# Norms over time taken in one piece ahead of the sequence groups of a token-embedding, attention and expert kernel

**Profiler page.** One profiled execution on the slowest core, in us unless ns is written; L12 is line 12 of the kernel. 1 busy time (PEld: TensorE's weight loads), 2 busy tenths in 40 slices (PEclk: granted clock), 3 DMA queues, 4 the chain that ended last, 5 costly groups with the idle time before them and its releaser, 6 DMA issues.

```text
span 747.4 us, 29103 instructions
## 1 busy us (share of the span) xinstructions
PE 695.1 (93%) x9847; PEld 517.1 (69%) x9847; DVE 628.6 (84%) x2072; ACT 480.5 (64%) x1155; POOL 314.8 (42%) x627
## 2 busy tenths in 40 slices
PE   2599999999999999999997899999999999999997
PEld 2366776777767777767765677777777777777775
DVE  2568888888888888888865699999999999999987
ACT  0077778778778777777786455555565555655552
POOL 1224454454454444544565344434444344444420
PEclk9999999999999999999999799999999999999999
DMA  5312122211122211122000000000000000000001
GB/s 120 87 52 57 50 50 57 51 50 48 55 50 49 57 52 49 53 55 49 3 1 2 2 16 15 14 8 13 14 14 14 14 7 14 14 14 14 8 17 23
DMA packets 45283, 24.91 MB, mean 33 GB/s; under 512 B 23874, under 2 KB 41154, under 8 KB 45250
## 3 DMA queue, kind: packets, MB, share of 16 engines
q1 hardware_dynamic: 42914, 23.93, 13.0%
q10 hardware_dynamic: 2336, 0.54, 0.4%
HBM read 20.11 MB, written 4.36 MB: 33 GB/s over the span
## 4 chain that ended last, share of the span: by engine, by line
PE 46%; issue 29%; POOL 16%; DVE 4%; ACT 2%; POOLq 1%; SPq 1%; DMA 1%; DVEq 0%
PE psO L650 18%; PE psT L631 8%; PE psS L631 8%; POOL heads L334 5%; PE psM L513 4%; POOL attn L338 4%; POOL resid L342 3%; PE psM L662 3%; PE psM L501 2%; ACT prob L701 1%; PE psM L659 1%; DVE xn L1045 1%; POOL rstd L394 1%; POOL var L391 1%; POOL rn L377 1%
## 5 line engine op out<-in xcount | busy, mean ns | idle before, releaser
L701 ACT ACTIVATE prob<-psS,nmax 128x128 f32<-128x128 f32 x512 | 141.0, 375 | 27.6 <-DVE nmax L846 27.5
L650 PEld LDWEIGHTS psO<-w_sb,hT 128*64 128x64 f32 x4096 | 130.5, 138 | 40.4 <-issue 25.8
L650 PE MATMUL psO<-w_sb,hT 128*64 128x64 f32 x4096 | 148.0, 226 | 0.3 <-DVE prod L927 0.3
L774 ACT ACTIVATE hT<-psT,b_sb 128x512 f32<-128x512 f32 x128 | 87.2, 682 | 83.2 <-PE psT L631 83.2
L774 ACT ACTIVATE hT<-psS,b_sb 128x512 f32<-128x512 f32 x128 | 81.0, 684 | 57.9 <-PE psS L631 57.9
L846 DVE TENSOR_REDUCE nmax<-psS 128x4 f32<-128x512 f32 x128 | 86.7, 680 | 13.5 <-PE psS L467 12.4
L937 DVE TENSOR_REDUCE yout<-prod 128x64 f32<-128x576 f32 x128 | 95.7, 748 | 1.4
L709 ACT COPY probT<-psT 128x512 f32<-128x512 f32 x128 | 79.2, 620 | 26.3 <-PE psT L476 26.3
L489 PE MATMUL psO<-u,probT 128*64 128x65 f32 x2048 | 86.7, 227 | 7.0 <-ACT probT L709 5.6
L927 DVE TENSOR_TENSOR prod<-psO,wfull 128x512 f32<-128x512 f32 x128 | 87.8, 686 | 3.5 <-PE psO L650 3.5
L489 PEld LDWEIGHTS psO<-u,probT 128*64 128x64 f32 x2048 | 70.9, 138 | 26.2 <-issue 12.5
(11 more groups left out here) (132 smaller groups left out, 1313.5 us busy)
## 6 DMA issues: line engine op xcount, KB each, us to landing
pe_rows<-table SPq DMA_DIRECT2D x128, 80.0 KB, 1.9
ids<-x_ids SPq DMA_DIRECT2D x32, 256.0 KB, 3.3
out<-yout SPq DMA_DIRECT2D x32, 128.0 KB, 2.0
qkv<-w_qkv SPq DMA_DIRECT2D x2, 192.0 KB, 3.2
w_f<-w ACTq DMA_DIRECT2D x2, 128.0 KB
w_sb<-w ACTq DMA_DIRECT2D x1, 256.0 KB
table<-emb_tab SPq DMA_DIRECT2D x1, 160.0 KB, 4.2
x_int<-x_ids SPq DMA_DIRECT2D x1, 64.0 KB, 1.9
```

What stands on the lines that cost most here:

```text
L650: last = pe.matmul(Y[b % 2][t:t + 64].rearrange("p (c e) -> p e c", e=E)[:, e, :], hT[opp][:, e, place(e % 2, b) * T + t:place(e % 2, b) * ...
L701: last = act.activation(prob[q][:, 2 * p + r, :], S[r][:, (2 * q + p) * T:(2 * q + p + 1) * T], ACT.Exp, bias=nmax[r][:, q, p:p + 1])
L774: act.activation(hT[par][:, e, :], L[e % 4][:], ACT.Gelu, bias=b1_sb[:, e:e + 1]).then_inc(b_gelu, 1)
```

**Old kernel.**

| what | value |
|---|---|
| median of 3 runs | 749.92 us (749.09 to 752.51) |
| profiled execution | 749.14 us, span 747.4 us |
| TensorE matmul busy | 695.1 us (93%) |
| VectorE busy | 628.6 us (84%) |
| ScalarE busy | 480.5 us (64%) |
| GpSimd busy | 314.8 us (42%) |
| pe_rows fetches | 128 issues of 80.0 KB, 1.9 us to landing |
| chain that ended last | PE 46%, issue 29%, POOL 16%, DVE 4% |

**Task.**

```python
# B, T, C = 128 sequences, 128 tokens, 64 channels; 4 heads; 8 experts, top 2
seq_mask  = seq_inputs != 0
length    = seq_mask.sum(1, keepdims=True)
pos_index = (length - arange(T) * seq_mask) * seq_mask
pe  = emb_table[pos_index]                          # (B, T, C)
nrm = sqrt(sum(pe * pe, axis=1, keepdims=True))     # over time, one per sequence and channel
pe  = pe / maximum(nrm, EPS)
h   = einsum('bji,bjh->bih', A_in, einsum('bth,oh->bto', pe, W_in)) + b_oah
h   = h + attention(layernorm(h))                   # 4 heads
h   = h + experts(layernorm(h))                     # 8 experts, 2 of them weighted in
```

**Change tried.** The sums of squares of all 128 sequences are made ahead of the first step. The ids come a second time, padded with 128 zeros on either side; GpSimd gathers from them, for each sequence, 256 ids from an offset of its length, which gives the mask in the order of the table's rows. Two transposes and six matmuls give all sums, VectorE clamps them once, and GpSimd raises 8 columns to the power -1/2 ahead of the steps and 14 more in each of steps 0 to 3. masses, own_mass, the mask copies and the squares in the table's rows go; a row is 384 bytes instead of 640.

```diff
-ROW = 3 * C // 2 + C
+ROW = 3 * C // 2
+PAD = 3 * T
...
+            pool.iota(row_i[:], pattern=[[0, 1]], base=0, channel_multiplier=PAD).then_inc(s_row, 1)
...
+            pool.wait_ge(s_window_i, 1)
+            pool.indirect_dma_start(shifted[:], None, x_pad.rearrange("b (t o) -> (b t) o", o=1),
+                                    bass.IndirectOffsetOnAxis(ap=window_i[:, 0:1], axis=0)).then_inc(s_shifted, 16)
...
-            def mask_columns(k, par):
-                ge(pool, pe_n2, k - 1)
-                pool.tensor_copy(maskg[par][:], maskT[:, bass.ds(k * GB, GB)]).then_inc(s_maskg, 1)
...
+            def invert_norms(first, end):
+                pool.tensor_tensor(rn[:, first:end], n2[:, first:end], minus_half[:, first:end], ALU.pow).then_inc(s_rn, 1)
+
+            pool.wait_ge(s_n2, 1)
+            invert_norms(0, 8)
...
-                if live(k):
-
-                    ge(pool, s_p1s, k - 1)
-                    pool.wait_ge(s_n2g, k + 1)
-                    pool.tensor_tensor(rn[par][:], n2g[par][:], minus_half[:, 0:GB // 2], ALU.pow).then_inc(s_rn, 1)
-                if live(k + 1):
-                    mask_columns(k + 1, 1 - par)
...
+                if at(k, 0, 1, 2, 3):
+                    invert_norms(8 + 14 * k, 22 + 14 * k)
...
+            pe.wait_ge(s_present, 1)
+            for c in range(2):
+                last = pe.transpose(PT[0][:, c * B:c * B + B], present[:, c * T:c * T + T], ident[:])
+            last.then_inc(s_presT, 1)
+            pe.wait_ge(s_sq, 1)
+            pe.wait_ge(s_presT_sb, 1)
             for d in range(2):
-                last = pe.matmul(O[0][d * C:d * C + C, 0:B // 2], emb0_sq[:], starts[:, d], start=True, stop=True)
+                where = O[0][d * C:d * C + C, 0:B // 2]
+                pe.matmul(where, emb0_sq[:], starts[:, d], start=True, stop=False)
+                for c in range(2):
+                    last = pe.matmul(where, emb_sq[:, c, :], presentT[:, c].rearrange("p (m d) -> p d m", d=2)[:, d],
+                                     start=False, stop=(c == 1))
             last.then_inc(s_n0, 1)
             pe.wait_ge(s_ld_att, 112)
             for h in range(HEADS):
...
-            pe.wait_ge(s_nrm0, 1)
+            pe.wait_ge(s_n2, 1)
...
-            def masses(k, par):
-
-                rows = pe_rows[par][:]
-                pe.wait_ge(s_rows[par], 32 * (k - par) + 64)
-                pe.wait_ge(s_maskg, k + 1)
-                ge(pe, s_u13, k - 1)
-                for b in range(GB):
-                    d = b % 2 * C
-                    last = pe.matmul(M[1][d:d + C, b // 2:b // 2 + 1], rows[:, b, 3 * C // 2:ROW],
-                                     maskg[par][:, b:b + 1], start=True, stop=True)
-                last.then_inc(pe_n2, 1)
...
+                pe.wait_ge(s_rows[par], 32 * (k - par) + 64)
                 pe.wait_ge(s_rel, k + 1)
...
                 pe.wait_ge(s_xn, g + 1)
-                if ahead:
-                    ge(pe, s_n2, g + 2)
+                ge(pe, s_u13, g)
...
+            dve.tensor_scalar(known[:], x_int[:], 0.0, None, ALU.not_equal).then_inc(s_known, 1)
...
+            dve.tensor_copy(row_f[:], row_i[:]).then_inc(s_row_f, 1)
...
+            dve.tensor_reduce(length[:], known[:], AX.X, ALU.add).then_inc(s_length, 1)
...
+            dve.tensor_tensor(window_f[:], row_f[:], length[:], ALU.add).then_inc(s_window, 1)
...
+            dve.tensor_copy(window_i[:], window_f[:]).then_inc(s_window_i, 1)
...
             relation(0, 0, 0)
             relation(0, 0, 2)
+            dve.wait_ge(s_shifted, 16)
+            dve.tensor_scalar(present[:], shifted[:], 0.0, None, ALU.not_equal).then_inc(s_present, 1)
+            dve.wait_ge(s_presT, 1)
+            dve.tensor_copy(presentT[:], PT[0][:, 0:2 * B].rearrange("p (c b) -> p c b", c=2)).then_inc(s_presT_sb, 1)
+            dve.wait_ge(s_n0, 1)
+            dve.tensor_scalar(n2[:], O[0][:, 0:B // 2], EPS_NRM ** 2, None, ALU.max).then_inc(s_n2, 1)
...
-            def own_mass(k, par):
-                dve.wait_ge(pe_n2, k + 1)
-                dve.tensor_tensor(n2[par][:], M[1][:, 0:GB // 2], nrm0[:, bass.ds(k * (GB // 2), GB // 2)], ALU.add) \
-                   .then_inc(s_n2, 1)
-                ge(dve, s_rn, k - 1)
-                dve.wait_ge(s_n2, k + 1)
-                dve.tensor_scalar(n2g[par][:], n2[par][:], EPS_NRM ** 2, None, ALU.max).then_inc(s_n2g, 1)
...
-                dve.wait_ge(s_rn, k + 1)
+                dve.wait_ge(s_rn, 1 if at(k, 0, 1, 2, 3) else 5)
```

More of the change, by code:

```diff
@@ L62, in ge, with build_program @@
         eng.wait_ge(sem, value)
-def build_program(nc, x, emb_ext, w_in_t, b_oah, w_qkv, w_out_t, b_out, gamma, beta, w_r, b_r,
+def build_program(nc, x, x_pad, emb_ext, w_in_t, b_oah, w_qkv, w_out_t, b_out, gamma, beta, w_r, b_r,
                   w1, b1_t, w2, b2, out):
@@ L84, in build_program @@
         ones_bf = sb("ones_bf", [128, 1], BF16)
-        minus_half = sb("minus_half", [128, GB])
+        minus_half = sb("minus_half", [128, B // 2])
         eps_ln = sb("eps_ln", [128, GB])
@@ L97, in build_program @@
         emb0_sq = sb("emb0_sq", [1, C])
-        nrm0 = sb("nrm0", [128, B // 2])
+        emb_sq = sb("emb_sq", [128, 2, C])
+        known = sb("known", [B, T])
+        length = sb("length", [B, 1])
+        row_i = sb("row_i", [B, 1], I32)
+        row_f = sb("row_f", [B, 1])
+        window_f = sb("window_f", [B, 1])
+        window_i = sb("window_i", [B, 1], I32)
+        shifted = sb("shifted", [B, 2 * T], I32)
+        present = sb("present", [B, 2 * T])
+        presentT = sb("presentT", [128, 2, B])
+        n2 = sb("n2", [128, B // 2])
+        rn = sb("rn", [128, B // 2])
         w_in_diag = sb("w_in_diag", [128, 2, C])
@@ L125, in build_program @@
         rel = ring("rel", [T, GB, T], BF16)
[L126 to L129, removed]
         p1s = ring("p1s", [128, GB // 2 * T])
@@ L193, in build_program @@
         s_xflt, s_xT, s_keyT, s_len, s_start, s_startf = (sem(n) for n in ("xflt", "xTd", "keyT", "len", "start", "startf"))
-        s_emb, s_table, s_e0, s_n0, s_nrm0 = (sem(n) for n in ("emb", "tabled", "e0", "n0", "nrm0d"))
+        s_emb, s_table, s_e0, s_sq, s_n0 = (sem(n) for n in ("emb", "tabled", "e0", "sq", "n0"))
+        s_known, s_length, s_row, s_row_f, s_window, s_window_i, s_shifted, s_present, s_presT, s_presT_sb = (
+            sem(n) for n in ("known", "length", "row", "row_f", "window", "window_i", "shifted", "present", "presT", "presT_sb"))
         s_fold, s_folded, s_w1 = sem("fold"), sem("folded"), sem("w1split")
@@ L200, in build_program @@
         s_rows = [sem("rows_a"), sem("rows_b")]
-        (s_rel, pe_n2, s_n2, s_n2g, s_rn, pe_p1, s_p1s, pe_o1, s_cnt, s_rcnt, s_h, s_halves, s_moments, s_var, s_rstd, s_xn) = (
-            sem(f"a_{n}") for n in ("rel", "pe_n2", "n2", "n2g", "rn", "pe_p1", "p1s", "pe_o1", "cnt", "rcnt", "h", "halves",
+        (s_rel, s_n2, s_rn, pe_p1, s_p1s, pe_o1, s_cnt, s_rcnt, s_h, s_halves, s_moments, s_var, s_rstd, s_xn) = (
+            sem(f"a_{n}") for n in ("rel", "n2", "rn", "pe_p1", "p1s", "pe_o1", "cnt", "rcnt", "h", "halves",
                                     "moments", "var", "rstd", "xn"))
@@ L219, in build_program @@
         b_biased = sem("b_biased")
-        s_heads2, s_maskg = sem("a_heads2"), sem("a_maskg")
+        s_heads2 = sem("a_heads2")
         b_whalf = sem("b_whalf")
@@ L365, in squares, with add_output_bias @@
                 pool.tensor_tensor(sq[par][:], xc[par][:], xc[par][:], ALU.mult).then_inc(b_sq, 1)
+            def add_output_bias(k):
+                dst = resid[:, bass.ds(k * GB + GB, GB), :]
+                pool.tensor_tensor(dst, dst, b_out_bc[:].unsqueeze(1).broadcast_to([T, GB, C]), ALU.add).then_inc(b_biased, 1)
             def inverse_deviation(k, par):
                 pool.wait_ge(b_var, k + 1)
-                pool.tensor_tensor(rstd[par][:], var[par][:], minus_half[:], ALU.pow).then_inc(b_rstd, 1)
+                pool.tensor_tensor(rstd[par][:], var[par][:], minus_half[:, 0:GB], ALU.pow).then_inc(b_rstd, 1)
             def step(k, par):
                 a = k - 2
-                if live(k):
-                    ge(pool, s_p1s, k - 1)
-                    pool.wait_ge(s_n2g, k + 1)
-                    pool.tensor_tensor(rn[par][:], n2g[par][:], minus_half[:, 0:GB // 2], ALU.pow).then_inc(s_rn, 1)
-                if live(k + 1):
-                    mask_columns(k + 1, 1 - par)
                 if live(a - 1):
@@ L393, in step @@
                     ge(pool, s_xn, k - 1)
-                    pool.tensor_tensor(rstd[par][:], var[par][:], minus_half[:], ALU.pow).then_inc(s_rstd, 1)
+                    pool.tensor_tensor(rstd[par][:], var[par][:], minus_half[:, 0:GB], ALU.pow).then_inc(s_rstd, 1)
+                if at(k, 0, 1, 2, 3):
+                    invert_norms(8 + 14 * k, 22 + 14 * k)
                 if at(k, NG, NG + 1):
@@ L550, in project, with turn_normalised @@
```

(29 more changed lines are left out.)

**After the run.** The edit saved 1.3% of the run time.

The changed kernel takes 740.49 us (740.13 to 740.99, four runs) against 750.83 us, the median of four runs of the kernel before: the ratio is 0.9869, with 0.9842 to 0.9896 as its 95% interval. It is faster by 1.3%.

The account below looks back on a forecast made before the run. The prediction took a step to be bound by a ring of short hand-overs among VectorE, TensorE and ScalarE, not one full engine. 749.9 - 8.4 + 2.6 - 1.0 = 743.1, said as 743.5 us, range 737 to 749.5.

Parts of the forecast that it names:

- the ring of hand-overs: Steady step: VectorE works nearly without a gap, TensorE and ScalarE wait in turn; removing two VectorE instructions frees about 0.4 us.
- The gain of a step: Steady steps: 0.28 us credited each, estimated between 0.16 and 0.44; 8.4 us over the 30 or so complete steps.
- the 0.4 us that VectorE gains: VectorE in a steady step: sum and clamp go ahead of the maximum; the gathered rows' scaling starts near 211.9, not 212.34.
- What precedes TensorE's transposes hangs on ScalarE's copies: TensorE in a steady step: work before the normalised rows' transposes depends on ScalarE's copies, so not all 0.4 us is usable.
- Power, mask copies and shorter rows as small beside the ring: Each step: GpSimd's power, the mask copies and the shorter rows lie beside the hand-overs and bring little.
- The late folds of the weights on TensorE: Before the groups: folds wait behind mask and new norms, first scaling moves from 20.98 to about 23.6 us, 2.6 us lost.
- 1.0 us for the second group: Second group, near the start: gives back about 1 us, as it no longer waits for GpSimd's power.

**Why the prediction was right, and what it mis-sized.**

The prediction said 743.5 us, with 737 to 749.5 as its range; measured are 740.49 us. Its main cause was right and is shown: the two small VectorE operations of each step (the sum of a group's squares and its clamp) stood in the ring of hand-overs between the engines that sets the step. With them alone put back, unread, the kernel took 747.86 us instead of 740.49. A steady step, the mean from step 10 to step 29, took 11.34 us instead of 11.03; the kernel before has 11.40. That the total came so near is in part luck: in the traces the gains are 13.6 us where the prediction had 9.4, and the losses 4.6 us where it had 2.6.

- **The gain of a step, put at 0.28 us, was too small.** From step 10 to step 29 a step fell by 0.37 us, and the two operations alone are worth 0.31 of it. The estimate took the 0.4 us that VectorE gains and cut it by what TensorE could use, looking only at VectorE's scaling of the gathered rows. VectorE's maximum for the attention comes earlier too, and the exponentials behind it. With the two operations alone put back ScalarE waited 0.84 us for that maximum, in the changed kernel 0.46 us. TensorE's transposes of the exponentials' results started 3.57 us after VectorE's division of the attention's sums instead of 3.29. Over the 27 intervals from step 4 on the traces differ by 10.20 us, where the prediction had 8.4 over some 30. The Trainium skill's page "VectorE: DVE Perf Modes" states in its section on the TRN2 errata that a VectorE operation reading SBUF pays a fixed cost per instruction, largest in relation for small operands. The trace agrees in kind: put back, the operations on two elements a partition took 0.15 and 0.17 us, and each moved its follower by 0.19.
- **"What precedes TensorE's transposes hangs on ScalarE's copies" was not borne out; the small gain credited to TensorE's work stood.** The four matmuls of the mask sums lay in TensorE's own order, and the transposes behind them started 0.33 us after them. Yet with these matmuls alone put back the kernel took 741.00 us and 11.05 us a step, since TensorE soon waits for VectorE's division, which frees PSUM. The matmuls behind that wait start 0.15 us after its end without the sums, after 0.26 us of idle time, and 0.16 us after it with them, after none.
- **Power, mask copies and shorter rows as small beside the ring: right for the rows; the power is worth nothing in a steady step.** With rows of 640 bytes again, the kernel took 741.12 us. With the two operations, the power and its wait all put back, and the scaling reading the power from a fixed tile, a steady step was 11.33 us, as without the power. The mask copies were not tried alone. The Trainium skill's page "DMA: Bandwidth & Descriptors" gives 512 bytes in its specifications as the least transfer for line rate, by which rows of 384 bytes might have been slower: here a fetch landed in 1.8 us instead of 1.9, and no loss is seen.
- **The late folds of the weights on TensorE, put at 2.6 us lost, were right and somewhat larger.** The first scaling starts 3.14 us later than before. The folds themselves took the 3.7 us that the prediction gave them; mask, transposes, copy and sums took 3.7 us from the start of the mask (15.89) to that of the folds (19.60) where it had 2.4, while the mask came 0.6 us sooner than it had reckoned. With only the folds moved ahead of the mask, the first scaling came 2.70 us earlier, the last one 2.68 us earlier, and the kernel took 737.38 us.
- **The first steps were mis-sized: 3.40 us gained** over the intervals from step 0 to step 4, where the prediction had 1.0 us for the second group besides its share of 0.28 us a step. The first interval alone gave 1.24 us: there the scaling had waited 0.88 us for GpSimd's power in the kernel before and now waits for nothing. Of the 3.40 us, 0.72 came back with the two VectorE operations alone, 1.03 with the four matmuls as well, and 2.19 when VectorE also read the matmuls' sums as before. How the rest divides wasn't taken apart.
- **What was not in the sum: 1.46 us lost behind the attention.** From the last scaling to the end the kernel before takes 375.25 us (747.4 less 372.15), the changed one 376.71 (738.4 less 361.69). In the traces, 3.14 lost in the folds and start, 3.40 and 10.20 gained in the steps, and 1.46 lost behind them make 9.0 us, the difference of the spans. This last term may belong to the two executions that were traced and not to the change: the granted clock there differs, and the kernel before has executions with either value (see the last section).

About 0.06 us of the 0.37 a step stay open. With the sums handed from TensorE to VectorE again a step took 11.34 us, with matmuls and power together 11.32, so neither brought them back; all parts with the mask copies and the wide rows at once were not tried.

**What to carry to other kernels.**

In a step made of hand-overs, look for the operations that stand between a wait and the engines that it releases, however small: two operations of 0.15 and 0.17 us cost 0.31 us in each steady step, while four matmuls ahead of a wait cost 0.02 us a step and rows two thirds longer nothing that shows. Follow every branch behind the operation that goes, here the exponentials as well as the scaling. What is hoisted ahead of a loop should not stand in front of work that was ready: moving the folds ahead of the hoisted norms brought the last step 2.68 us forward.

**What the runs showed of the hardware.**

**A computed address behind a wait.** Two runs had VectorE's scaling of the gathered rows wait for a power that GpSimd makes in the same step. Where the scaling read its factor from columns at a computed address, it started 0.29 us after the power's end, and the step was 11.53 us; with a fixed tile 0.08 us and 11.33 us. The trace of the first has a register instruction of 0.05 us at the scaling and that of the second none; the rest of the difference of 0.21 us has no row of its own. The two programs also differ in the first small operation (a sum or a maximum) and in one more wait, long met by then. The changed kernel computes its address too, but its waits are long met there, and its scaling starts before the maximum ahead of it has ended (207.39 against 207.47).

**TensorE's clock at the hand-over.** Where attention ends, the granted clock falls from 1.00 towards 0.50, which is the lower level, 1.2 GHz. In the 10 us ahead of these rows TensorE was busy for 8.44 us in both kernels. The stretches of the kernel before (busy times, then the granted clock):

```profile
400.00:410.00 10.00, 6.43 (x67) 5.21 (x65) 6.47 (x21) 6.14 (x14) 6.88 (x11) 0.83 0.00 1
410.00:420.00 10.00, 7.34 (x45) 4.34 (x45) 4.55 (x19) 4.94 (x11) 4.63 (x10) 0.63 0.01 2
420.00:430.00 10.00, 10.00 (x151) 7.66 (x147) 7.05 (x21) 5.34 (x10) 3.48 (x8) 0.86 0.01 3
```

and of the changed kernel, whose attention ends some 10 us earlier:

```profile
390.00:400.00 10.00, 5.97 (x55) 4.69 (x52) 6.27 (x20) 5.47 (x13) 6.87 (x12) 0.65 0.01 2
400.00:410.00 10.00, 8.91 (x35) 5.74 (x33) 4.34 (x18) 5.25 (x10) 3.68 (x8) 0.50 0.00 1
410.00:420.00 10.00, 10.00 (x147) 7.62 (x147) 6.25 (x19) 4.99 (x9) 4.34 (x9) 0.82 0.01 2
```

The mean over the three is 0.77 before and 0.66 after. In these two traces all other stretches from 360 to 460 us show 1.00. The traces with the VectorE operations or the matmuls alone, with both, or with the sums handed over are of the first sort, 0.77 over such 30 us and 375.3 to 376.0 us from the last scaling to the end. Those with wide rows, with the folds first, or with the power's wait and the computed address are of the second, 0.66 and 376.5 to 377.0 us. Two lie between: with the power read from a fixed tile 0.66 and 376.2 us, with matmuls and power together 0.71 and 375.8 us.

The sort is not fixed by the kernel. Over the whole of an execution the mean granted clock of the kernel before ran from 0.984 to 0.991 in 19 executions beside the first experiments: the four at 0.984 took 751.41 to 752.13 us, the other fifteen 748.60 to 750.52. Beside the later experiments those at 0.984 took 749.63 to 752.02 us, those at 0.991 748.66 to 750.30. Its traced execution (749.14 us) has 0.991, and all four of the changed kernel have 0.984 to 0.986. So 1 to 1.5 us between two traces can come from the clock behind the steps; what tips it was not tried.
